# A four-layer graph network: row blocks of ScalarE, the gates of layer four, and the last edges of a layer

**Profiler page.** How to read it: one execution, slowest core, us unless ns; L and a number is a source line. 1 busy time by engine, 2 the same in 40 slices (tenths; PEclk the granted TensorE clock), 3 DMA queues, 4 the chain that set the end, 5 groups by cost and what they waited for, 6 DMA issues and landing times.

```text
span 3830.1 us, 66912 instructions
## 1 busy us (share of the span) xinstructions
PE 2985.6 (78%) x12911; PEld 2238.1 (58%) x12911; DVE 1367.9 (36%) x3894; ACT 887.4 (23%) x2117; POOL 2876.9 (75%) x3052
## 2 busy tenths in 40 slices
PE   3667676666787777787788888989998878788787
PEld 2455565555565555555566666666666656566565
DVE  7787777767211211111122222222221222222221
ACT  4665555555100000000011111111111111111111
POOL 7777777777777777777777777777777777777775
PEclk7888888888878888888899999999998998999999
DMA  8444334444444444444444444444443444444443
GB/s 205 115 115 116 115 116 115 115 115 116 131 118 118 117 117 117 116 118 118 117 123 130 130 129 130 130 130 130 133 127 115 117 116 116 116 115 117 115 115 93
DMA packets 223352, 465.04 MB, mean 121 GB/s; under 512 B 70907, under 2 KB 119026, under 8 KB 222944
## 3 DMA queue, kind: packets, MB, share of 16 engines
q0 software_dynamic: 145728, 398.13, 36.3%
q10 hardware_dynamic: 50234, 44.73, 3.9%
q1 hardware_dynamic: 26982, 17.85, 1.9%
HBM read 428.44 MB, written 32.00 MB: 120 GB/s over the span
## 4 chain that ended last, share of the span: by engine, by line
POOL 72%; issue 23%; PE 2%; ACTq 1%; DVE 0%; DMA 0%; ACT 0%; POOLq 0%; DVEq 0%
POOL both L714 72%; PE ps L1439 1%; ACTq L856 1%; PE pB L474 1%; ACTq L891 0%; ACTq L851 0%; DMA both<-msg_dram,idx 0%; PE pB L475 0%; DVE ust L1123 0%; PE pB L507 0%; DMA idx_first<-in_src_dram 0%; PE ps L1406 0%; PE pA L467 0%; ACT tT L530 0%; ACT both L561 0%
## 5 line engine op out<-in xcount | busy, mean ns | idle before, releaser
L1439 PE MATMUL ps<-both,onehot 128*125 x7200 | 2017.8, 423 | 455.3 <-DMA both<-h_dram,idx 233.1
L1439 PEld LDWEIGHTS ps<-both,onehot 128*125 128x125 f32 x7200 | 1385.8, 206 | 923.4 <-issue 735.3
L714 POOL DMA_INDIRECT both<-h_dram,idx x1453 | 1373.7, 945 | 443.1 <-issue 442.5
L714 POOL DMA_INDIRECT both<-in_x_dram,idx x757 | 717.1, 947 | 230.8 <-issue 230.8
L714 POOL DMA_INDIRECT both<-msg_dram,idx x731 | 692.8, 948 | 223.0 <-issue 222.7
L1105 DVE SCALAR_TENSOR_TENSOR onehot<-dstf,bound,pI 128x2250 f32<-128x2250 f32 x200 | 511.6, 2558 | 41.8 <-issue 41.8
L530 ACT COPY tT<-pA 128x500 f32<-128x500 f32 (+1 forms) x200 | 104.0, 520 | 1479.0 <-PE pA L467 1199.4
L828 ACT ACTIVATE both<-both,usc 128x256 f32<-128x256 f32 x782 | 401.9, 588 | 28.7 <-DVE usc L1144 28.3
L585 DVE TENSOR_SCALAR aggn<-ps,rdeg 125x256 f32<-125x256 f32 x150 | 72.6, 484 | 808.5 <-PE ps L1439 806.8
L1123 DVE BATCH_NORM_STATS2 ust<-both 128x6 f32<-128x256 f32 x782 | 280.0, 412 | 148.4 <-DMA both<-in_x_dram,idx 98.9
L467 PE MATMUL pA<-ident,aggn 125*128 125x125 f32 x400 | 93.7, 323 | 273.6 <-DVE aggn L585 272.8
(11 more groups left out here) (172 smaller groups left out, 2103.4 us busy)
## 6 DMA issues: line engine op xcount, KB each, us to landing
both<-h_dram SPq DMA_DIRECT2D x4352, 1.0 KB
both<-h_dram ACTq DMA_DIRECT2D x2432, 1.0 KB
both<-in_x_dram SPq DMA_DIRECT2D x2176, 1.0 KB
both<-msg_dram SPq DMA_DIRECT2D x2176, 1.0 KB
both<-h_dram,idx POOLq DMA_INDIRECT x1453, 3.1
both<-in_x_dram,idx POOLq DMA_INDIRECT x757, 3.0
both<-msg_dram,idx POOLq DMA_INDIRECT x731, 3.7
h_dram<-Hs ACTq DMA_DIRECT2D x100, 112.0 KB
```

The lines of the kernel that those rows point to most:

```text
L714: g.indirect_dma_start(ring[:, at:at + D], None, table, bass.IndirectOffsetOnAxis(idx[:, c:c + 1], 0))\
L1439: i = pe.matmul(ps[q][0:TN, 0:n], onehot[:, q, j, :], both[:, bass.ds(offs[j], n)], start=(j == 0 and (L == 0 or t >= HEADS)), stop=(j == ...
```

**Old kernel.**

| what | before |
|---|---|
| median of 3 executions | 3837.12 us (3834.16 to 3837.29) |
| the profiled execution's own time | 3832.05 us |
| its span | 3830.1 us |
| TensorE busy | 2985.6 us (78%) |
| GpSimd busy | 2876.9 us (75%) |
| VectorE busy | 1367.9 us (36%) |
| ScalarE busy | 887.4 us (23%) |
| chain that ended last | POOL 72%, issue 23%, PE 2%, ACTq 1% |
| gathers by GpSimd | 757 + 1453 + 731 = 2941 |

**Task.**

```python
h = x.at[0].set(mask_embed)
for i in range(L):                      # L = 3
    agg = jax.ops.segment_sum(h[src], dst, num_segments=N) / deg
    z = agg @ Wl[i] + b[i] + h @ Wr[i]
    z = (z - rmean[i]) * jax.lax.rsqrt(rvar[i] + EPS) * gamma[i] + beta[i]
    if i != L - 1:
        z = jax.nn.relu(z)
    h = z + h
...
for r in range(W_rel.shape[0]):         # fourth layer: two kinds of edge
    msgs = jnp.where((rel == r)[:, None], edge_nn(S, W_rel[r], b_rel[r]), msgs)
agg = jax.ops.segment_sum(msgs, dst, num_segments=n_nodes)
gates = agg @ W_ih.T + b_ih + b_hh
i, f, g, o = jnp.split(gates, 4, axis=-1)
c = jax.nn.sigmoid(i) * jnp.tanh(g)
hn = jax.nn.sigmoid(o) * jnp.tanh(c)
x = jax.nn.relu(hn @ W1.T + b1)
x = jax.nn.relu(x @ W2.T + b2)
return x @ W3.T + b3
```

**Patch.** ScalarE's blocks are given in rows for each place where it fetches: 10 and 26 rows a tile in layer two (8 and 24 before), 12, 8 and 8 in layer three (three times 8 before), and twice 8 in layer four as before, with up to 16 indices loaded at once. By the kernel's own schedule this makes 12 chunks of layer two and 9 of layer three. Chunk 781, the last, with its 32 edges, joins SyncE's list in all four layers. In layer four ScalarE starts on the four gates in pB when those matmuls are done, the bias of the last matrix is added ahead of the wait for its input, and six matmuls and one whose results are not used are put into the stages of the very last tile.

```diff
-ROW_CHUNKS = list(range(ROWS_FROM, CHUNKS, ROWS_EVERY))
+ROW_CHUNKS = [*range(ROWS_FROM, CHUNKS, ROWS_EVERY), CHUNKS - 1]
-OWN_BLOCKS = {1: (1, 3), 2: (2, 1), 3: (1, 1)}
+OWN_ROWS = {1: (10, 26), 2: (12, 8, 8), 3: (8, 0, 8)}
-BLOCK = 8
+LOAD = 16
...
@@ SyncE
-                        for p0 in range(0, P, 16):
+                        skip = P - rows_in(m)
+                        for p0 in range(skip, P, 16):
...
-                                sp.dma_start(ring[p0 + u:p0 + u + 1, at:at + D].bitcast(U8),
+                                sp.dma_start(ring[p0 - skip + u:p0 - skip + u + 1, at:at + D].bitcast(U8),
...
@@ TensorE, pe_gates
                     i = pe.matmul(o, wih[:, m, g * P:(g + 1) * P], tT[:, q, m, :],
                                   start=(m == 0), stop=(m == 1))
+                if c == 3:
+                    i.then_inc(s_zin, 1)
...
@@ TensorE, pe_w3
+            pe.matmul(pE[0:TN, 0:D], ones[0:1, 0:TN], b3r[0:1, :], start=True, stop=False)
             pe.wait_ge(s_w2c, t + 1)
-            pe.matmul(pE[0:TN, 0:D], z12[:, 1, :], w3[:, :], start=True, stop=False)
-            pe.matmul(pE[0:TN, 0:D], ones[0:1, 0:TN], b3r[0:1, :], start=False, stop=True).then_inc(s_w3, 1)
+            pe.matmul(pE[0:TN, 0:D], z12[:, 1, :], w3[:, :], start=False, stop=True).then_inc(s_w3, 1)
...
@@ ScalarE, act_gates
-            a.wait_ge(s_z, k + 1)
+            a.wait_ge(s_zin, t + 1)
...
+                if c == 4:
+                    a.wait_ge(s_z, k + 1)
...
@@ ScalarE, own_rows(L, t, place)
+                at = t * sum(OWN_ROWS[L]) + sum(OWN_ROWS[L][:place])
+                end = min(at + OWN_ROWS[L][place], P * len(OWN_CHUNKS[L]))
...
+                while at < end:
                     m, p0 = at // P, at % P
+                    n = min(end - at, P - p0, LOAD)
+                    at += n
...
@@ TensorE, the stages of a layer's last tile
                     for j, stage in stages(L, TILES - 1).items():
+                        if L == LAYERS:
+                            for _ in range({9: 6, 11: 1}.get(j, 0)):
+                                pe.matmul(pA[:, 256:512], ident[:, :], wih[:, 0, 0:D], start=True, stop=True)
                         stage()
```

More of the change, by code:

```diff
@@ L44 @@
 ROWS_EVERY, ROWS_FROM = 44, 70
-ROW_CHUNKS = list(range(ROWS_FROM, CHUNKS, ROWS_EVERY))
+ROW_CHUNKS = [*range(ROWS_FROM, CHUNKS, ROWS_EVERY), CHUNKS - 1]
 NRC = len(ROW_CHUNKS)
-OWN_BLOCKS = {1: (1, 3), 2: (2, 1), 3: (1, 1)}
+OWN_ROWS = {1: (10, 26), 2: (12, 8, 8), 3: (8, 0, 8)}
 OWN_SLOTS = {1: 4, 2: 2, 3: 2}
 OWN_SEMS = 4
-BLOCK = 8
+LOAD = 16
 def own_last(L, m):
-    return ((m + 1) * P // BLOCK - 1) // sum(OWN_BLOCKS[L])
+    return ((m + 1) * P - 1) // sum(OWN_ROWS[L])
 def own_begin(L, m):
-    return m * P // BLOCK // sum(OWN_BLOCKS[L])
+    return m * P // sum(OWN_ROWS[L])
 def own_chunks(L):
-    every = ceil(P / BLOCK / sum(OWN_BLOCKS[L]) * PER_TILE)
+    every = ceil(P / sum(OWN_ROWS[L]) * PER_TILE)
     for c0 in range(every, CHUNKS):
@@ L135, in slot, with rows_in @@
     return row_slot(ROW_CHUNKS.index(c)) if c in ROW_CHUNKS else (c + shift(L)) % R
+def rows_in(m):
+    return LASTE if ROW_CHUNKS[m] == CHUNKS - 1 else P
 def own_count(L, m):
@@ L143, in row_count @@
 def row_count(L, m):
-    return sum(16 * P for i in range(L + 1) for r in range(NRC)
+    return sum(16 * rows_in(r) for i in range(L + 1) for r in range(NRC)
                if r % ROW_SEMS == m % ROW_SEMS and (i, r) <= (L, m))
@@ L164, in last_reader @@
     return max(t for t in range(TILES) if s_low(t) <= c)
-OWN_EVERY = {i: own_chunks(i)[0] for i in OWN_BLOCKS}
-OWN_CHUNKS = {i: own_chunks(i)[1] for i in OWN_BLOCKS}
+OWN_EVERY = {i: own_chunks(i)[0] for i in OWN_ROWS}
+OWN_CHUNKS = {i: own_chunks(i)[1] for i in OWN_ROWS}
 def by_rows(L):
@@ L388, in gnn @@
         s_z = sem("s_z")
+        s_zin = sem("s_zin")
         s_add = sem("s_add")
@@ L785, in _ @@
                 e0 = (ROWS_FROM + 1 - ROWS_EVERY) * P
-                a.dma_start(sidx_sp[:, k, :], of[e0:e0 + NRC * ROWS_EVERY * P]
+                a.dma_start(sidx_sp[NRC - 1:NRC, k, :], of[E - P:E].rearrange("(a e) -> a e", a=1))\
+                    .then_inc(s_sidx_in, 16)
+                a.dma_start(sidx_sp[0:NRC - 1, k, :], of[e0:e0 + (NRC - 1) * ROWS_EVERY * P]
                             .rearrange("(m c e) -> m c e", c=ROWS_EVERY, e=P)[:, ROWS_EVERY - 1, :])\
@@ L838, in units, with own_rows @@
                     unit_rows(u)
-            def own_rows(L, t, u0, u1):
+            def own_rows(L, t, place):
+                if L not in OWN_CHUNKS:
+                    return
                 nodes, table = (N, (x, H[1], H[2])[L]) if L < LAYERS else (2 * N, MSG)
                 flat = table.rearrange("(a n) d -> a (n d)", a=1).bitcast(U8)
-                for u in range(u0, u1):
-                    at = (t * sum(OWN_BLOCKS[L]) + u) * BLOCK
+                at = t * sum(OWN_ROWS[L]) + sum(OWN_ROWS[L][:place])
+                end = min(at + OWN_ROWS[L][place], P * len(OWN_CHUNKS[L]))
+                if t == 0 and place == 0:
+                    all_stored(a, L)
+                while at < end:
                     m, p0 = at // P, at % P
-                    if m >= len(OWN_CHUNKS[L]):
-                        return
+                    n = min(end - at, P - p0, LOAD)
+                    at += n
                     at0 = own_at[L][m % OWN_SLOTS[L]]
@@ L851, in own_rows @@
                     _, rows = nc.values_load_multi_w_load_instructions(
-                        sidx_own[L][m:m + 1, L // LAYERS, p0:p0 + BLOCK], engines=(mybir.EngineType.Activation,),
+                        sidx_own[L][m:m + 1, L // LAYERS, p0:p0 + n], engines=(mybir.EngineType.Activation,),
                         min_val=0, max_val=(nodes - 1) * 4 * D,
                         skip_runtime_bounds_check_because="the indices of the edges' sources")
-                    for e in range(BLOCK):
+                    for e in range(n):
                         a.dma_start(scr[p0 + e:p0 + e + 1, at0:at0 + D].bitcast(U8),
                                     flat[:, bass.ds(rows[e], 4 * D)]).then_inc(s_own[m % OWN_SEMS], 16)
[L859 to L870, removed]
             general = flag_of(a)
@@ L896, in _ @@
                         act_turned(a, L, k, q)
-                        rows_in_wait(L, t)
+                        own_rows(L, t, 0)
                         if L == 0 and t + 1 < STEPS:
@@ L914, in _ @@
                             act_turned_h(a, t)
-                            rows_between(L, t)
+                            own_rows(L, t, 1)
                             ready(a, s_y2, t)
                             act_y1(a, t)
-                            rows_behind(L, t)
+                            own_rows(L, t, 2)
                             if t + 2 < TILES:
@@ L1059, in _ @@
             step(v.tensor_scalar(slot_of, slot_of, R - 1, None, ALU.bitwise_and))
-            v.wait_ge(s_sidx_in, 96)
+            v.wait_ge(s_sidx_in, 128)
             for of in (sidx_sp, *(sidx_own[i] for i in OWN_CHUNKS if i == LAYERS)):
```

**Outcome.** The edit cost 2.5% of the run time.

| | before | after |
|---|---|---|
| median of 5 executions | 3837.12 us (3834.16 to 3838.68) | 3932.29 us (3931.66 to 3934.6) |
| ratio after / before | | 1.0251, 95% interval 1.0237 to 1.0265 |
| span of the profiled execution | 3830.1 us | 3930.1 us |

A forecast was written before the change was run, and what follows sets the result against it. The prediction took GpSimd's gathers, 1.25 us a chunk, to bound the kernel until the last layer's end. Gathers 5.0 us plus tail 3.0 us made 8.0 us, so 3829.1 us, range 3825 to 3834 us.

The forecast's parts named there:

- ScalarE's longer blocks delay its copies and stores: At two more layer boundaries GpSimd waits, 8.3 us, giving 3837.4 us, no gain; 0.41 for within 0.2%.
- GpSimd bounds every layer: From the start to the last layer's end, gathers set the pace at 1.25 us a chunk; TensorE mostly waits.
- Six gathers fewer, four of them on the path, 5.0 us: Layers two and three: two gathers fewer in each count, 4 x 1.25 = 5.0 us; layers one and four give nothing.
- the gather taken out of the first layer: End of layer one: no gain, GpSimd only waits 1.25 us longer than its 4.13 us for a store of h_dram.
- The last chunk in SyncE's queue: End of each layer: SyncE's 32 more rows should be fetched long before they are read.
- The tail, 3.0 us: Serial chain behind the last tile, plus the tile before: together 3.0 us gained.
- The tile before the last: Tile before the last one: gains some 0.7 us from the earlier gates.
- the gates that start earlier: Last tile: the four gates in pB no longer wait for the 1.06 us of pC matmuls, about 0.8 us.
- the bias matmul ahead of the wait: Last tile: the bias matmul of 1.21 us moves in front of the wait for ScalarE, 1.2 us.
- the clock that the dummy matmuls keep up: Last tile: the 1.19 us at L523 may halve, but dummy matmuls outlast their gap; 0.3 us net.

**Why the prediction was wrong.**

**The main cause.** The change made ScalarE's loads of row indices start 8 bytes past a multiple of 16 bytes in layer two, and such a load costs about 0.24 us an index: 3.79 us for 16 indices against 1.30 us, 2.48 us for 10 against 1.20 us. ScalarE fetches its rows of a tile in two blocks. The first runs beside the matmuls of z, and the second lies in ScalarE's loop: its loads went from 2.5 us (3 x 0.83) to 6.3 us (3.79 + 2.48), and two more rows at 0.33 us add 0.65 us, 4.4 us together. ScalarE's loop in layer two grew to 21.7 us a tile, from 17.2 us in a tile of before (from 1070.10 to 1087.31 us) whose chain of waits was ScalarE's as well. That is longer than the 18.8 us in which GpSimd fetches a tile's chunks (752 gathers of 1.25 us for 50 tiles), so that TensorE waited for ScalarE, the ring's places came free late, and GpSimd stood still for 108.7 us (0.9 us before). Layer two took 1046.7 us instead of 942.7. With the same 36 rows split 12 + 24, which starts every load at a multiple of 4 indices, the kernel took 3824.25 us, and with the split left alone and each load begun at the multiple of 4 below, 3824.62 us. With nothing but the old kernel's index table moved by 8 bytes it took 4137.4 us (3832.97 us unmoved, on the same chip as these three), and a load of 8 took 1.98 us instead of 0.82: layer two became 109.5 us longer and layer three 193.7 us. The cause is shown from both sides. In which shares the longer loads and TensorE's lower granted clock (0.77 for 0.84 in a stretch of layer two) made up the 104 us was not separated; with the starts mended both were gone.

**The step that failed.** The prediction counted the rows that ScalarE took over as free: it priced what GpSimd lost, and had no term for what ScalarE got. It named the right way to go wrong, "ScalarE's longer blocks delay its copies and stores", and sized it as two waits of 4.13 us at the ends of layers, 8.3 us together. It came as one overrun in every tile with ScalarE rows, 104 us in layer two. The sum held no price for an index load, and no account of ScalarE's room: its busy share of 23% leaves out loads and DMA issues. The trace of before showed how little room there was. Between 1040 and 1060 us, where the kernel catches up after 12.5 us of weight transfers that ScalarE issued from 1020.3 us on, the chain of waits ran through ScalarE's queue (share of that stretch by line, before):

```profile
by line: ACTq L856 40.3%; ACTq L851 16.7%; PE pB L474 12.6%; issue 9.8%; ACTq L460 9.8%; PE pB L475 5.8%; ACT tT L530 2.9%; DVE Hs L591 2.2%; ACTq L459 1.8%; ACTq L528 0.1%
```

Its copies followed one another there at 1051.16, 1070.10 and 1087.31 us, 17.2 to 18.9 us apart (in the longer one a single DMA issue took 1.95 us), and ScalarE waited in between only for the matmuls of z and the addition behind them. So the loop had some 1.6 us to spare in that tile against GpSimd's 18.8, and the change asked for 4.4; 17.2 + 4.4 is 21.6, and 21.7 was measured. That GpSimd bounds every layer, the premise of the sum, no longer held in layer two.

**Six gathers fewer, four of them on the path, 5.0 us.** In the kernel as changed nothing of this could be seen in layer two. With the starts mended (the split 12 + 24) the mechanism held, but the size did not last. Layer three begins 2.3 us earlier than before and layer four 4.7 us. These are differences of single traced executions, the one of before taken on another chip, and the start of layer two alone lies anywhere from 967.30 to 968.60 us in the five traces, so the tenths are not firm. Then GpSimd met a wait that the prediction did not have in layer four: before the first gather that needs the last tiles' messages it stood for the store of msg_dram (with the split 12 + 24):

```profile
2886.98 0.95 POOL L724 DMA_INDIRECT both<-msg_dram,both  x1 [0.30 <-issue]
2889.31 0.94 POOL L724 DMA_INDIRECT both<-msg_dram,idx  x1 [1.39 <-DMA msg_dram<-both]
```

That is 1.1 us more than the usual 0.30, and the gathers of layer four were about 1 us slower together (mean step behind that wait 1.2541 us against 1.2527), which may be chance. The gather from which the chain leaves GpSimd came at 3790.97 us instead of 3793.58: 2.6 us of the 5.0. The claim that the gather taken out of the first layer is worth nothing held: GpSimd's wait at its end grew to 5.53 us from 4.13, and layer two began at 967.30 us instead of 967.33. The last chunk in SyncE's queue held nothing up: in layer four its rows were issued by 3787.3 us, 16 us before GpSimd's last gather.

**The tail, 3.0 us.** It gave more, 5.0 us: from the gather where the chain leaves GpSimd to the end, 36.5 us before and 31.5 us with the split 12 + 24. The tile before the last gained 0.9 us (0.7 predicted). The last tile's own stages, from its copy of the sums to the last addition, went from 12.83 us (3812.51 to 3825.34) to 9.95 us (3808.86 to 3818.81), 2.9 us where 2.3 were predicted: 0.8 for the gates that start earlier, 1.2 for the bias matmul ahead of the wait, 0.3 net for the clock that the dummy matmuls keep up. The gates gave 0.9 us, and the matmuls of the last two matrices 2.0 us where 1.5 had been counted. Its lines, with the split 12 + 24:

```profile
3812.30 1.06 PE L512 MATMUL pC<-tT,wih 128*128 128x125 f32 x8
3812.56 1.13 ACT L570 ACTIVATE both<-pB,bihc 128x125 f32<-128x125 f32 x4 [2.26 <-PE pB L512]
3813.19 2.76 PE L1463 MATMUL pA<-wih,ident 128*128 128x256 f32 x12
...
3815.78 0.66 PE L521 MATMUL pD<-both,w 128*128 128x125 f32 x4
...
3817.38 0.69 PE L529 MATMUL pE<-b3r,ones 1*125 1x256 f32 x2
...
3818.00 0.70 PE L531 MATMUL pE<-w,both 128*125 128x256 f32 x2
```

The gates start 0.26 us after the pC matmuls begin, not after they end; the dummy matmuls (L1463) end as the next input comes, so they cost next to nothing, where the prediction took them to outlast the gap. The last matmul takes 0.70 us instead of 1.19, at a granted clock of 1.00 instead of 0.50. Another 1.1 us came between the last addition and the end of the span, with the last stores; nothing in the change bears on it, and it may be chance.

**The sum.** With the starts mended the kernel is 8.7 us faster by the medians, 3832.97 to 3824.25 us, and 7.6 us by the spans of the traced executions; 8.0 had been predicted. That agreement is partly luck: GpSimd gave 2.6 instead of 5.0, the tail 5.0 instead of 3.0. For the kernel as changed, the missing term, 104 us, was 13 times the whole sum.

**What to carry to other kernels.**

Before an engine is given more to issue, read its loop in the timeline from one fixed point to the same point in the next tile, with loads and DMA issues in it: busy shares leave them out, and an engine at 23% busy here had some 1.6 us of room in 18.8. A change of sizes also changes addresses; when an uneven split such as 10 + 26 replaces 8 + 24, sort the durations of the affected instructions by where they start as well as by how long they are. The same price can cost very different amounts in different places: with the index table moved by 8 bytes a load of 8 was 1.2 us longer everywhere, and layer two lost 109.5 us (four loads a tile), layer three, where ScalarE fetches at three places between stages that wait for one another and TensorE was 89% busy before, 193.7 us (three loads a tile), and layer four with the tail 4.3 us (two loads a tile). How much of layer three's loss came from the spread and how much from TensorE's granted clock, 0.81 for 0.99, is open.

**What the runs showed of the hardware.**

Loading registers from a table in SBUF took a time that depends on the start. From a multiple of 16 bytes, 4 indices took 0.53 to 0.60 us, 8 took 0.72 to 0.84, 12 took 0.96 to 1.11 (in layer three, with its other work, 1.25 to 1.42), and 16 took 1.3, some 0.06 us for each index more. But 6 took 1.05 us and 10 took 1.20, more than 8 and 12 did. From 8 bytes past it, 6 took 1.6 us, 8 took 1.98, 10 took 2.48, 14 took 3.3 and 16 took 3.8, about 0.24 us an index. As an estimate from these medians, a load takes about 0.3 us and then 0.22 to 0.27 us for each step, where a step is four indices at once if the load began at a multiple of 16 bytes, and a single index otherwise, as for the two left over of 6 and of 10; from the wrong start no step of four seems to be taken at all. So the number of indices is best a multiple of 4 too. Starts 4 or 12 bytes past, and the same on engines other than ScalarE, were not tried. Why it is so was not tried either: the Trainium skill, "SBUF — State Buffer", Specifications (TRN2), states that SBUF's cachelines are 16 bytes and that each access which crosses to a new line pays. The step of 16 bytes is the one seen here, but one line more to cross would not cost 0.24 us for every index. The Trainium skill, "Runtime: NRT & Kernel Launch", Instruction fetch mechanics, gives about 200 ns a register for loads of registers from HBM. The slow loads here, from SBUF, are close to that rate, and the fast ones are about three times faster.

TensorE's granted clock fell along with the waits, from 0.84 to 0.77 between 1200 and 1500 us, and was 0.86 in that stretch with the split 12 + 24. So it came and went with the slow loads, but that idle time alone sets it is not shown: with the table moved, the clock was 0.78 for 1.00 between 2200 and 2600 us, where TensorE was busy for 357.9 us of 400, against 358.6 before. Which part of the loss the clock carried was not separated.
